# Graph-layer kernel: mixed products first, scaled in place in PSUM, main products summed onto them

### Which function is being tuned?

```python
p = leaky_relu(points, 0.01)                          # (4, 256, 512)
g = take_along(p, 8 nearest neighbours)               # (4, 256, 8, 512)
c  = einsum('oi,bin->bon', w[i], p)
gn = einsum('oi,bikn->bokn', w[i], g)
points = (c + gn.sum(over the 8)) / 9 + points
```

### Which lines change?

The mixed products of a step now come before its main products, into the pair of banks that the step's parity names. ScalarE scales them there by `UNMIX`, and the main products are summed onto them. `y_hi` is copied from the sum and `y_lo` is the sum less `y_hi`; `y_rest` is gone. On TensorE the mixed products of s+1 stand between the two halves of the output products of s-1; on VectorE `r_mixed` of s+1 stands first in the step.

```diff
-            def y_step(s, w, b, first=False):
...
+            def y_mixed(s):
+                l, b = STEPS[s]
+                pe.wait_ge(r_mixed_ready, s + 1)
+                if s >= 2:
+                    pe.wait_ge(y_lo_ready, s - 1)
+                for q in range(NB):
+                    dst = wide[s % 2][:, q * C:(q + 1) * C]
+                    for h in range(CH):
+                        mm = nc.tensor.matmul(dst, r_mixed[:, b, h, q * P:(q + 1) * P], w_mixed[:, l % BLOCKS, h, :],
+                                              start=(q % 2 == 0 and h == 0), stop=(q % 2 == 1 and h == CH - 1))
+                mm.then_inc(mixed_done, 1)
+
+            def y_main(s):
+                l, b = STEPS[s]
                 pe.wait_ge(r_low_ready, CH * s + CH)
-                if not first:
-                    pe.wait_ge(y_rest_ready, s)
+                pe.wait_ge(y_seeded, s + 1)
                 for q in range(NB):
-                    dst = wide[MAIN][:, q * C:(q + 1) * C]
+                    dst = wide[s % 2][:, q * C:(q + 1) * C]
                     for h in range(CH):
...
+                        nc.tensor.matmul(dst, r_high[:, b, h, q * P:(q + 1) * P], w_high[:, l % BLOCKS, h, :],
+                                         start=False, stop=False, skip_group_check=True)
+                        mm = nc.tensor.matmul(dst, r_low[:, b, h, q * P:(q + 1) * P], w_low[:, l % BLOCKS, h, :],
+                                              start=False, stop=(q % 2 == 1 and h == CH - 1),
+                                              skip_group_check=True)
                 mm.then_inc(main_done, 1)
...
-            for s, (l, b) in enumerate(STEPS):
-                y_step(s, l % BLOCKS, b, first=(s == 0))
-                if s == 0:
-                    square_row(B - 1)
-                else:
+            y_mixed(0)
+            square_row(B - 1)
+            for s in range(B * LAYERS):
+                y_main(s)
+                if s > 0:
...
-                    out_step(s - 1, STEPS[s - 1][1], out_pieces(s - 1))
+                    out_step(s - 1, out_pieces(s - 1)[:1])
+                if s < LAST_STEP:
+                    y_mixed(s + 1)
+                if s > 0:
+                    out_step(s - 1, out_pieces(s - 1)[1:])
...
+            def y_seed(s):
+                act.wait_ge(mixed_done, s + 1)
+                nc.scalar.mul(wide[s % 2][:, :], wide[s % 2][:, :], UNMIX).then_inc(y_seeded, 1)
...
+            y_seed(0)
             for s in range(B * LAYERS):
                 if s + 1 >= B - 1 and s + 1 <= LAST_STEP:
                     relu_parts(s + 1)
                 y_high(s)
+                if s < LAST_STEP:
+                    y_seed(s + 1)
...
-            def split_y(s):
+            def y_low(s):
                 dve.wait_ge(y_hi_ready, s + 1)
...
+                nc.vector.tensor_tensor(y_lo[:, s % 2, :, :], wide[s % 2][:, :].rearrange("p (q o) -> p q o", q=NB),
+                                        y_hi[:, s % 2, :, :].bitcast(fp32), ALU.subtract).then_inc(y_lo_ready, 1)
...
             for s in range(B * LAYERS):
-                split_y(s)
+                if B - 1 <= s + 1 <= LAST_STEP:
+                    relu_mixed(s + 1)
+                y_low(s)
                 if s == 0:
                     distances(B - 1)
                 if s > 0:
                     update(s - 1, 0, ALL, 2 * out_at(s - 1), 0)
-                if B - 1 <= s + 1 <= LAST_STEP:
-                    relu_mixed(s + 1)
-                if s > 0:
                     update(s - 1, 1, ALL, 2 * out_at(s - 1) + 1, 1)
```

More of the change, by code:

```diff
@@ L70, in knn_blocks_kernel @@
             pass
-        y_rest = sb("y_rest", [P, NB, C], fp32)
         y_hi = sb("y_hi", [P, 2, NB, C], fp32r)
         y_lo = sb("y_lo", [P, 2, NB, C], fp32r)
-        pad = sb("pad", [P, KT * N - 2 * N - 4 * NB * C], fp32)
+        pad = sb("pad", [P, KT * N - 4 * NB * C], fp32)
         rest = sb("rest", [P, N], fp32)
@@ L105, in knn_blocks_kernel @@
         SQ_BANK, LOW_BANKS, TR_BANKS = 4, (5, 4), (4, 5)
-        MAIN, MIXED, ODD_WIDE, EVEN_WIDE = 0, 1, 2, 3
+        ODD_WIDE, EVEN_WIDE = 2, 3
         ALL = slice(0, N)
@@ L167, in knn_blocks_kernel @@
         main_done = sem("main_done")
-        y_rest_ready = sem("y_rest_ready")
+        y_seeded = sem("y_seeded")
         y_hi_ready = sem("y_hi_ready")
@@ L316, in y_step @@
-                mm.then_inc(main_done, 1)
[L317 to L324, removed]
@@ L325, in y_step @@
-                mm.then_inc(mixed_done, 1)
-            def out_step(s, b, pieces):
-                for n, (h, cols, to) in enumerate(pieces):
+                        nc.tensor.matmul(dst, r_high[:, b, h, q * P:(q + 1) * P], w_high[:, l % BLOCKS, h, :],
[3 more added lines that the diff above has]
+                                              skip_group_check=True)
@@ L330, in out_step @@
+                mm.then_inc(main_done, 1)
+            def out_step(s, pieces):
+                b = STEPS[s][1]
+                for n, (h, cols, to) in pieces:
                     for q in range(NB):
@@ L339, in out_pieces @@
             def out_pieces(s):
-                return LAST_OUT if s == LAST_STEP else tuple((h, ALL, 2 * out_at(s) + h) for h in range(CH))
+                return tuple(enumerate(LAST_OUT if s == LAST_STEP else ((h, ALL, 2 * out_at(s) + h) for h in range(CH))))
             for i in range(NB):
@@ L394, in _ @@
             pe.wait_ge(state_ready, CH * LAST_STEP)
-            out_step(LAST_STEP, STEPS[LAST_STEP][1], LAST_OUT)
+            out_step(LAST_STEP, out_pieces(LAST_STEP))
         @block.scalar
@@ L435, in relu_parts @@
                     nc.scalar.mul(r_high[:, b, h, :], relu[:, h, :], LEAN).then_inc(r_high_ready, 1)
+            def y_seed(s):
+                act.wait_ge(mixed_done, s + 1)
+                nc.scalar.mul(wide[s % 2][:, :], wide[s % 2][:, :], UNMIX).then_inc(y_seeded, 1)
             def y_high(s):
                 act.wait_ge(main_done, s + 1)
-                nc.scalar.copy(y_hi[:, s % 2, :, :], wide[MAIN][:, :].rearrange("p (q o) -> p q o", q=NB))\
+                nc.scalar.copy(y_hi[:, s % 2, :, :], wide[s % 2][:, :].rearrange("p (q o) -> p q o", q=NB))\
                     .then_inc(y_hi_ready, 1)
```

### What did one profiled run look like?

The page is one execution under the profiler, slowest core; times in us unless marked ns, Lnnn a source line. Parts: engine busy times, 40 slices in busy tenths (PEclk is TensorE's granted clock), DMA queues, the critical chain, the costliest instruction groups (busy, mean ns, idle before and its releaser), DMA issues.

```text
span 351.2 us, 4578 instructions
## 1 busy us (share of the span) xinstructions
PE 336.7 (96%) x1816; PEld 268.3 (76%) x1816; DVE 239.8 (68%) x345; ACT 129.6 (37%) x197; POOL 84.8 (24%) x75
## 2 busy tenths in 40 slices
PE   5999999999999989988899899999999999999996
PEld 2667666666666778877788788888889888888984
DVE  0156378468457474999965877779598687779773
ACT  1116113120411224336445726463552626464410
POOL 2002000200200002225304605243251525235200
PEclk9999999999999999999999999999999999999999
DMA  7994433433120000000000000000000000000023
GB/s 254 336 329 188 149 120 121 149 119 121 55 94 0 3 0 3 0 0 2 0 2 0 0 2 0 3 1 0 2 0 3 0 2 0 2 0 0 10 112 119
DMA packets 7444, 20.20 MB, mean 58 GB/s; under 512 B 640, under 2 KB 1920, under 8 KB 6400
## 3 DMA queue, kind: packets, MB, share of 16 engines
q1 hardware_dynamic: 7424, 19.93, 16.7%
HBM read 17.83 MB, written 2.10 MB: 57 GB/s over the span
## 4 chain that ended last, share of the span: by engine, by line
PE 77%; DVE 13%; ACT 4%; issue 4%; DMA 1%; DVEq 1%
PE wide L249 30%; PE wide L334 24%; PE wide L323 7%; PE wide L312 6%; PE wide L314 6%; DVE y_rest L549 4%; DVE y_lo L553 3%; DVE r_mixed L473 3%; DVE state L561 2%; ACT y_hi L440 2%; PE wide L256 1%; ACT relu L432 1%; DMA points<-in_ctx_dram 1%; PE wide L300 1%; DVE gram L536 1%
## 5 line engine op out<-in xcount | busy, mean ns | idle before, releaser
L232 POOL TENSOR_TENSOR r_low<-relu,r_high 128x512 fp32r<-128x512 f32 x64 | 82.6, 1305 | 245.2 <-ACT r_high L435 245.2
L249 PE MATMUL wide<-points 128*128 128x512 f32 (+3 forms) x384 | 109.9, 440 | 4.1 <-DMA points<-in_ctx_dram 4.1
L334 PE MATMUL wide<-adj,y_hi 128*128 128x512 f32 (+1 forms) x260 | 101.6, 392 | 0.8 <-DVE state L561 0.8
L334 PE MATMUL wide<-adj,y_lo 128*128 128x512 f32 (+1 forms) x260 | 101.4, 391 | 0.0
L249 PEld LDWEIGHTS wide<-points 128*128 128x128 f32 x384 | 65.7, 192 | 38.5 <-issue 19.4
L549 DVE TENSOR_TENSOR y_rest<-wide,y_hi 128x1024 f32<-128x1024 f32 x32 | 39.1, 1221 | 43.5 <-ACT y_hi L440 43.5
L312 PE MATMUL wide<-w_high,r_high 128*128 128x256 f32 x256 | 62.9, 284 | 2.1 <-DVE y_rest L549 1.0
L314 PE MATMUL wide<-w_low,r_low 128*128 128x256 f32 x256 | 62.4, 281 | 0.0
L440 ACT CAST y_hi<-wide 128x1024 fp32r<-128x1024 f32 x32 | 32.2, 1008 | 68.5 <-PE wide L314 68.5
L334 PEld LDWEIGHTS wide<-adj,y_hi 128*128 128x128 f32 x260 | 48.9, 188 | 11.2 <-DVE state L561 1.2
L334 PEld LDWEIGHTS wide<-adj,y_lo 128*128 128x128 f32 x260 | 48.9, 188 | 9.9
(11 more groups left out here) (50 smaller groups left out, 141.9 us busy)
## 6 DMA issues: line engine op xcount, KB each, us to landing
points<-in_ctx_dram SPq DMA_DIRECT2D x8, 1024.0 KB, 5.2
points<-in_ctx_dram SPq DMA_DIRECT2D x8, 256.0 KB, 3.3
points<-in_ctx_dram SPq DMA_DIRECT2D x4, 512.0 KB, 5.5
state<-in_x_dram SPq DMA_DIRECT2D x4, 512.0 KB, 13.3
out_dram<-state SPq DMA_DIRECT2D x3, 512.0 KB, 2.8
rest<-in_ctx_dram SPq DMA_DIRECT2D x8, 128.0 KB, 5.2
w_raw<-in_fside_BxSxS_dram SPq DMA_DIRECT2D x1, 1024.0 KB, 12.6
last_row<-in_ctx_dram SPq DMA_DIRECT2D x1, 1024.0 KB, 16.9
```

The lines of the kernel that those rows point to most:

```text
L232: nc.gpsimd.tensor_tensor(r_low[:, b, h, :], relu[:, h, :], r_high[:, b, h, :].bitcast(fp32), ALU.subtract).then_inc(r_low_ready, 1)
L249: mm = nc.tensor.matmul(bank[i][:, 0:N - i * P], points[:, t, i * P:(i + 1) * P], points[:, t, i * P:N], start=(t == 0), stop=False)
L334: mm = nc.tensor.matmul(bank[to][:, cols], part[:, s % 2, q, h * P:(h + 1) * P], adj[:, b, q, cols], start=(q == 0 and part is y_hi), stop ...
```

### How long did it take before?

| | |
|---|---|
| time, median of 3 runs | 355.42 us (353.47 to 355.86) |
| profiled execution, its time / its span | 353.02 us / 351.2 us |
| TensorE busy (matmul / weight load) | 336.7 us (96%) / 268.3 us (76%) |
| VectorE busy | 239.8 us (68%) |
| ScalarE busy | 129.6 us (37%) |
| GpSimd busy | 84.8 us (24%) |
| TensorE idle before the mixed products, until `r_mixed` | 5.1 us, 7 times |
| chain that ended last | TensorE 77%, VectorE 13%, ScalarE 4% |
| granted TensorE clock | 1.0 throughout |

### Did it help?

New time over old: 1.0752, so slower.

| | before | after |
|---|---|---|
| time, median | 354.67 us (353.47 to 355.86) | 381.72 us (379.62 to 382.35) |
| ratio to before | | 1.0752 (1.0691 to 1.0814) |
| profiled execution, time / span | 353.02 / 351.2 us | 382.35 / 380.5 us |

What follows compares the result with a forecast made beforehand. The prediction took a loop through ScalarE, GpSimd, VectorE and TensorE to bound the layer steps at 7.6 us against 6.88. 355.4 + 21 for the loop + 5 for batches back after three steps = 381 us, range 370 to 389.

Steps and rivals of the forecast that it cites:

- ring: Layer stage: scaling, next ReLU, r_low, r_mixed, mixed products, next scaling; binds 29 steps from step 3, 21 us more.
- One turn: Scaling 1.01, ReLU to r_low 1.37, two r_low 2.56, r_mixed 1.22, mixed products 1.22: 7.38, with hand-overs 7.6 us.
- The wait: TensorE was forecast to wait before the mixed products in nearly every step; no separate size given.
- hand-overs: Four passes from engine to engine in one round of the loop, estimated at about 0.05 us each.
- The step before the change: Layer stage, TensorE setting the pace: about 6.88 us a step, from the first and last of 32 steps' mixed products.
- batches that come back after three steps: In 11 steps the ReLU's second half waits for later output products: 5.48 against 4.94, some 5 us more in all.
- The rival that the chain of ScalarE, GpSimd and VectorE would go round faster than TensorE's work: Loop stays under TensorE's work, 5.1 us of r_mixed waits vanish: 350 us; faster by over 1% given 0.04.
- the extra ScalarE pass: Experiments' rival: about 1 us a step exposed between mixed and main products, whatever the order; no chance given.

### Why was the prediction right in its ring and total, and where its sum was off?

The layer stage works in 32 steps, numbered from 0, one layer of one batch each. The largest single cause of the 27 us is a ring that the new scaling closes on ScalarE. ScalarE works in order, and the scaling of a step's mixed products, which waits for TensorE, stood ahead of the leaky ReLU from which the next step's mixed products are made. One turn takes 7.39 us, while TensorE's own work of a step takes about 6.65. From step 3 on the changed kernel takes 25.9 us longer than the kernel before (227.2 against 201.4, by the profiled executions). With the scaling taken out altogether these steps take 213.5 us, so the ring is 13.7 of the 25.9; that kernel took 364.25 us in all, and what else it won lies ahead of step 3. With the ReLU moved ahead of the scaling where the data allow it, and every operation kept, the kernel fell from 381.72 to 362.45 us, and the steps from 11 on that the ring alone had set to 6.64 to 6.68 us; 4.7 us of this gain are not the ring's but come from steps 9 and 10, as the move also puts one ReLU ahead of a copy.

The other 12.1 us stand without any scaling. They point to the new place of the mixed products, which ask for their `r_mixed` earlier; that `r_mixed` also moved in VectorE's list was not varied apart from it. In six of the later steps the batch was last worked on three steps before, and its state comes from output products that now stand behind the mixed ones: a wait of about 1 us each. In steps 9 and 10 (4.7 us, some 1.5 of it under a lower granted clock) and in step 3 (2.9 us) the ReLU of step 9 or 3 stands behind ScalarE's one-time copies for the last batch, as it did before, but now TensorE needs its result earlier.

Point by point, for a forecast of 381 us:

- The wait was put ahead of the mixed products in nearly every step. It is there: 29 waits, 26.1 us, against 7 and 5.1 before.
- One turn was put at 7.6 us. It measured 7.39. The hand-overs, an estimate of 0.05 each, were 0.02 to 0.04 where there were any, and the scaling holds the next ReLU for 0.92, not for the 1.01 that its row lasts: the ReLU starts before the row of the scaling ends. The Trainium skill, "PSUM — Partial Sum Buffer", section "Engine vs sequencer instructions", says that ScalarE's queue is strictly first in, first out. The trace agrees in order, since no ReLU passes a scaling, with starts 0.92 us apart.
- The ring was put at 0.72 us in each of the 29 steps from step 3 on, 21 us, and this term was mis-sized: it measured 13.7. Taking the scaling out shortens 17 steps (7, 8 and fifteen from step 11 on) by 0.7 to 0.8 us each, and the other 12 by about 0.1 or less, because another way is nearly as long there.
- The step before the change was put at 6.88 us. That is a mean of a stage with two parts: steps 4 to 6 took 8.05 us already, while VectorE was also building the last batch's neighbours, and steps 11 to 31 took 6.68. Steps 4 to 6 went only to 8.25, and to the same 8.25 with the scaling taken out, so the ring took nothing there. It took more later: steps 11 to 31 went from 140.2 to 157.8 us, 12.2 of them the ring's.
- For batches that come back after three steps 0.5 us more was forecast; it measured 7.82 - 7.39 = 0.43. But this wait does not hang on the ring, as the forecast had it, an addition to a step that the ring already sets: with the ring gone it still costs about 1 us a step.
- Not foreseen were step 3, with 9.51 us against 6.66, and steps 9 and 10, with 10.59 and 9.35 against 7.37 and 7.75. Ahead of step 9 ScalarE's copy of the last neighbour matrix comes between the scaling and the ReLU. It is the copy and not the scaling that counts: with the scaling taken out the three steps still took 9.51, 10.49 and 9.32 us.

ScalarE's timeline of that stretch in the changed kernel (start, duration, engine, line, operation):

```profile
187.92 1.01 ACT L450 ACTIVATE wide<-wide 128x1024 f32<-128x1024 f32 x1 [2.61 <-PE wide L312]
190.24 1.93 ACT L428 CAST adj<-wide 128x1024 fp32r<-128x1024 bf16 x2 [1.32 <-PE wide L299]
192.06 0.64 ACT L442 ACTIVATE relu<-state 128x512 f32<-128x512 f32 x1
```

The ReLU starts 4.14 us after the scaling, not 0.92, since the copy itself waits for TensorE. So the terms were off both ways: from step 3 on 26 us were forecast, 21 for the ring and 5 for the batches after three steps, and 25.9 came, 13.7 for the ring and 12.1 that stand without it. That the total fits so closely is luck.

The rival that the chain of ScalarE, GpSimd and VectorE would go round faster than TensorE's work has no support: 7.39 against about 6.65. That the extra ScalarE pass is the cost by itself has none either: the run with the pass kept and moved is as fast as the one without it. And with the mixed products put after both halves of the output products, so that `r_mixed` is hardly ever late but the scaling is no longer hidden, the kernel took 388.07 us, with 35.7 us of waits for the scaling.

### What carries over to other kernels?

When a change gives an in-order engine a new operation that waits for a late result, look at what stands behind it in that engine's list, and ask whether the same operation of the next round depends on that; if it does, add up one turn, and compare it with the step of the busiest engine, whatever the shares of busy time say. Place such an operation behind the work that does not need it. When an operation moves up in the busiest engine's list, ask in the same way what stands ahead of its inputs, one-time copies too: they are now needed earlier. Take the base from the steps the ring will bind, one by one, not from the mean of the stage.

### What did the runs show of the hardware?

- VectorE's `r_mixed`, with two inputs in SBUF, and GpSimd's `r_low` hold each other up: in the run with `r_mixed` in two halves, a half of 0.69 us took about 1.7 beside a running `r_low`, and an `r_low` of 1.30 took 1.51 behind a running half.
- TensorE's clock fell after the longest of the new waits. The changed kernel in windows (bounds; busy time and number for TensorE, weight load, VectorE, ScalarE and GpSimd; granted clock; DMA share; GB/s):

```profile
190.00:194.00 4.00, 4.00 (x35) 3.73 (x33) 0.47 (x1) 3.69 (x6) 0.56 (x1) 1.00 0.01 4
194.00:197.00 3.00, 0.46 (x3) 0.03 (x1) 1.02 (x1) 1.45 (x2) 1.95 (x2) 1.00 0.00 0
...
198.00:199.00 1.00, 1.00 (x7) 1.00 (x7) 0.94 (x2) 0.00 (x0) 0.00 (x0) 0.50 0.00 0
...
201.00:202.00 1.00, 1.00 (x7) 0.85 (x6) 0.10 (x1) 0.44 (x1) 0.48 (x1) 1.00 0.00 0
```

After 2.80 us without a product TensorE was at the lower of its two levels, 1.2 GHz, for about 3.4 us, and step 10 took 9.35 us where steps of its kind take 7.82. With the scaling taken out the same wait of 2.80 us stood there, the granted clock was 0.50 from 191 to 194 us, and step 10 took 9.32. In the run with the ReLU moved ahead of the scaling, whose longest wait was 2.1 us, the clock stayed at 1.0 through the layer steps. The 0.5 level thus costs some 1.5 of the 27 us, a follow-up of the wait behind the copy and not a cause of its own.
